# One two-tile output projection in place of two, with the turn of every engine in another order

## The edit

The output projection of both tiles becomes one job, M1: eight products of 256 columns over `oT` of both tiles, where M0 and M1 had eight of 128 columns each. It waits for both evictions of `oT`, and both evictions wait for it. It writes bank 0; M0 and M1 wrote bank 6. The jobs of TensorE and the calls of the other engines come in another order, with other banks and other ages (`AGE` and `FREED`, left out here, follow that order). Each turn now begins at xf, where it began at AV0.

```diff
--- before.py
+++ after.py
@@ -73,25 +73,25 @@
           "V1": "eV1", "B1": "mu1", "V0": "eV0", "T": "st", "z": "ez", "D0": "eD"}
 TURNS0 = max(AGE0.values()) + 1
 
-PE_JOBS = [("AV0", 2), ("PT1", 0), ("q0", 4), ("xnT", 6), ("qT0", 2), ("k0", 0), ("kT0", 6), ("AV1", 2), ("S0", 4),
-           ("q1", 2), ("qT1", 6), ("F0", 0), ("kT1", 4), ("F1", 1), ("F2", 7), ("S1", 2), ("k1", 4), ("M0", 6),
-           ("Y", 7), ("M1", 6), ("PT0", 0), ("V1", 2), ("xf", 7), ("V0", 0)]
...
-BANKS = {"AV": 2, "PT": 2, "q": 2, "xnT": 1, "qT": 2, "k": 2, "kT": 2, "S": 2, "F": 1, "M": 1, "Y": 1, "V": 2, "xf": 1}
+PE_JOBS = [("xf", 2), ("V1", 0), ("AV0", 6), ("PT1", 0), ("q0", 4), ("xnT", 2), ("qT0", 6), ("k0", 0), ("kT0", 2),
+           ("AV1", 6), ("S0", 4), ("q1", 6), ("qT1", 0), ("kT1", 2), ("k1", 4), ("F2", 1), ("S1", 2), ("F1", 7),
+           ("F0", 6), ("M1", 0), ("Y", 2), ("V0", 6), ("PT0", 4)]
...
+BANKS = {"xf": 1, "V": 2, "AV": 2, "PT": 2, "q": 2, "xnT": 1, "qT": 2, "k": 2, "kT": 2, "S": 2, "F": 1, "M": 1, "Y": 1}
 BANK_OF = dict(PE_JOBS)
...
-FIRST = ("q0", "k0", "V1")
...
+FIRST = ("q0", "k0", "V0")
 TURNS = max(AGE.values()) + 1
 LN_LAG = 2
 
@@ -530,7 +530,7 @@
                     waited = set()
                     for b in range(bank, bank + BANKS[name[:-1] if name[-1].isdigit() else name]):
                         user, i = holder(place, b)
-                        if user is None or user in waited or (name, user) == ("M1", "M0"):
+                        if user is None or user in waited:
                             continue
                         waited.add(user)
                         pe.wait_ge(done[FREED[user]], upto(i))
@@ -605,10 +605,12 @@
                                                                 v4[r, n, w, hp * HD:(hp + 1) * HD],
                                                                 pT[r, hp, w * WINDOW:(w + 1) * WINDOW], start=True, stop=True)
                     elif kind == "M":
-                        pe.wait_ge(done[f"evO{n}"], upto(i))
+                        for t in range(TPS):
+                            pe.wait_ge(done[f"evO{t}"], upto(i))
                         for c in range(NPAIR):
-                            last = nc.tensor.matmul(ps[:, n * P:(n + 1) * P], cur[:, C_WO + c * DIM:C_WO + (c + 1) * DIM],
-                                                    oT[:, n, c, :], start=(c == 0), stop=(c == NPAIR - 1))
+                            last = nc.tensor.matmul(ps[:, 0:SEQ].rearrange("p (t n) -> p t n", t=TPS),
+                                                    cur[:, C_WO + c * DIM:C_WO + (c + 1) * DIM],
+                                                    oT[:, :, c, :], start=(c == 0), stop=(c == NPAIR - 1))
                     elif kind == "xf":
                         pe.wait_ge(done["xm"], upto(i))
                         last = transposes(ps, [xmT[:, t * P:(t + 1) * P] for t in range(TPS)])
@@ -792,7 +794,7 @@
                     if step.on(name):
                         i = step.instance(name)
                         act.wait_ge(done[f"AV{t}"], upto(i))
-                        act.wait_ge(done[f"M{t}"], upto(i - 1))
+                        act.wait_ge(done["M1"], upto(i - 1))
                         nc.scalar.activation(oT[:, t], psum[:, BANK_OF[f"AV{t}"] // 2, :].rearrange("p (c n) -> p c n", n=P),
                                              ACT.Copy).then_inc(done[name], 1)
 
@@ -843,7 +845,6 @@
                         if in_place():
                             act.sem_inc(stepped["outputs"], 1)
                             return
-                        act.wait_ge(done["M0"], upto(step.instance("wm") - 1))
                         act.wait_ge(done["M1"], upto(step.instance("wm") - 1))
                         nc.scalar.activation(cur[:, C_WO:C_W1], stage[:, C_WO:C_W1], ACT.Copy).then_inc(stepped["outputs"], 1)
                         act.wait_ge(stepped["outputs"], upto(step.layer))
@@ -901,20 +902,24 @@
                         nc.scalar.activation(gel[0:rows, c, :], banks[0:rows, BANK_OF[f"F{c}"], SEQ:2 * SEQ], ACT.Gelu,
                                              bias=cur[0:rows, C_F + 2 + c:C_F + 3 + c]).then_inc(done[name], 1)
 
+                queries(1)
+                keys(1)
+                exponentials(0)
+                act.preload_act_table_set(GELU_SET)
+                square(1, 1)
+                gelu(2)
                 gelu(1)
+                query_weights()
                 gelu(0)
-                gelu(2)
                 act.preload_act_table_set(EXP_SET)
+                exponentials(1)
+                key_weights()
                 ffn_weights()
-                query_weights()
-                square(1, 1)
-                key_weights()
-                exponentials(1)
+                output_weights()
+                values(0)
+                result_weights()
                 weights(0)
-                output_weights()
-                result_weights()
                 values(1)
-                values(0)
                 guesses()
                 outputs(0)
                 centred()
@@ -924,13 +929,9 @@
                 queries(0)
                 square(0, 1)
                 keys(0)
+                value_weights()
                 outputs(1)
-                value_weights()
                 square(1, 0)
-                queries(1)
-                exponentials(0)
-                act.preload_act_table_set(GELU_SET)
-                keys(1)
 
             turns(act, turn)
 
@@ -1209,15 +1210,19 @@
                                                                  ALU.add, ALU.add)
                         ins.then_inc(done["ya"], 1)
 
+                rotary_table()
+                rotate(0, 0)
+                square_sums(0, 0)
+                rotate(0, 1)
                 square_sums(0, 1)
                 scores(0)
                 rotate(1, 0)
+                square_sums(1, 0)
                 denominators(0)
-                square_sums(1, 0)
+                scores(1)
+                gated(2)
                 gated(1)
                 gated(0)
-                gated(2)
-                scores(1)
                 rotate(1, 1)
                 result()
                 square_sums(1, 1)
@@ -1226,10 +1231,6 @@
                 layer_stats()
                 clamped()
                 roots()
-                rotary_table()
-                rotate(0, 0)
-                square_sums(0, 0)
-                rotate(0, 1)
                 chain_back()
 
             turns(dve, turn)
@@ -1325,14 +1326,6 @@
                         nc.gpsimd.tensor_tensor(prob[:, t], prob[:, t], rden[:, t, :].unsqueeze(2).to_broadcast([P, HEADS, KEYS]),
                                                 ALU.mult).then_inc(done[name], 1)
 
-                half_sums(0, 1)
-                add(0, 0)
-                normalise(1, 1)
-                half_sums(1, 0)
-                add(0, 1)
-                weigh(0)
-                half_sums(1, 1)
-                add(1, 0)
                 add(1, 1)
                 weigh(1)
                 take()
@@ -1340,6 +1333,14 @@
                 normalise(0, 1)
                 half_sums(0, 0)
                 normalise(1, 0)
+                half_sums(0, 1)
+                normalise(1, 1)
+                add(0, 0)
+                half_sums(1, 0)
+                add(0, 1)
+                weigh(0)
+                half_sums(1, 1)
+                add(1, 0)
 
             turns(pool, turn)
 
```

More of the change, by code:

```diff
@@ L74 @@
 TURNS0 = max(AGE0.values()) + 1
-PE_JOBS = [("AV0", 2), ("PT1", 0), ("q0", 4), ("xnT", 6), ("qT0", 2), ("k0", 0), ("kT0", 6), ("AV1", 2), ("S0", 4),
-           ("q1", 2), ("qT1", 6), ("F0", 0), ("kT1", 4), ("F1", 1), ("F2", 7), ("S1", 2), ("k1", 4), ("M0", 6),
-           ("Y", 7), ("M1", 6), ("PT0", 0), ("V1", 2), ("xf", 7), ("V0", 0)]
-AGE = {"AV0": 2, "PT1": 2, "q0": 0, "xnT": 3, "qT0": 1, "k0": 0, "kT0": 1, "AV1": 2, "S0": 1, "q1": 0, "qT1": 1,
[8 rows of a table removed]
-BANKS = {"AV": 2, "PT": 2, "q": 2, "xnT": 1, "qT": 2, "k": 2, "kT": 2, "S": 2, "F": 1, "M": 1, "Y": 1, "V": 2, "xf": 1}
-BANK_OF = dict(PE_JOBS)
[L90 to L93, removed]
-FIRST = ("q0", "k0", "V1")
+PE_JOBS = [("xf", 2), ("V1", 0), ("AV0", 6), ("PT1", 0), ("q0", 4), ("xnT", 2), ("qT0", 6), ("k0", 0), ("kT0", 2),
+           ("AV1", 6), ("S0", 4), ("q1", 6), ("qT1", 0), ("kT1", 2), ("k1", 4), ("F2", 1), ("S1", 2), ("F1", 7),
+           ("F0", 6), ("M1", 0), ("Y", 2), ("V0", 6), ("PT0", 4)]
+AGE = {"xf": 3, "V1": 1, "AV0": 2, "PT1": 2, "q0": 0, "xnT": 3, "qT0": 1, "k0": 0, "kT0": 1, "AV1": 2, "S0": 1,
[8 rows of a table added]
+BANKS = {"xf": 1, "V": 2, "AV": 2, "PT": 2, "q": 2, "xnT": 1, "qT": 2, "k": 2, "kT": 2, "S": 2, "F": 1, "M": 1, "Y": 1}
+BANK_OF = dict(PE_JOBS)
+FREED = {"xf": "xn", "V1": "evv1", "AV0": "evO0", "PT1": "evp1", "q0": "rq0", "xnT": "evxn", "qT0": "evq0",
+         "k0": "rk0", "kT0": "evk0", "AV1": "evO1", "S0": "ms0", "q1": "rq1", "qT1": "evq1", "kT1": "evk1",
```

(3 more changed lines are left out.)

## The program it belongs to

```python
x = hidden_states                                   # (8, 256, 128)
x = layernorm(x + taylor_attention(x))              # first stage, not touched by the change
y = x
for i in range(6):                                  # the layers: everything below is in the turns
    s = shift_tokens(y)
    q, k, v = split(s @ Wqkv[i])                    # 128 -> 3 * 1024, 16 heads of 64
    q, k = rotary(l2norm(q) * qs, l2norm(k) * ksc)
    p = softmax(8 * q @ window(k).T + mask)         # windows of 32, each sees 64 keys
    a = p @ window(v)
    y = a.reshape(256, 1024) @ Wo[i] + y            # the output projection
    s = shift_tokens(y)
    hg = (layernorm(s) * g + b) @ W1[i] + b1
    u, gate = split(hg)                             # 341 each
    y = u * gelu(gate) @ W2[i] + b2 + y
x = layernorm(x + y)
```

## Baseline

| | before |
|---|---|
| median of three | 1892.01 us |
| the profiled execution: its own time | 1895.7 us |
| its span in the trace | 1893.9 us |
| mean granted TensorE clock | 0.983 |
| TensorE matmuls busy | 1784.0 us (94%) |
| TensorE weight loads busy | 1303.5 us (69%) |
| VectorE busy | 1350.3 us (71%) |
| GpSimd busy | 1269.5 us (67%) |
| ScalarE busy | 1147.6 us (61%) |
| share of TensorE in the chain that ended last | 78% |

### Profiler output for the unedited kernel

How to read it: one execution, slowest core, us unless ns; L and a number is a source line. 1 busy time by engine, 2 the same in 40 slices (tenths; PEclk the granted TensorE clock), 3 DMA queues, 4 the chain that set the end, 5 groups by cost and what they waited for, 6 DMA issues and landing times.

```text
span 1893.9 us, 76848 instructions
## 1 busy us (share of the span) xinstructions
PE 1784.0 (94%) x32960; PEld 1303.5 (69%) x32960; DVE 1350.3 (71%) x2080; ACT 1147.6 (61%) x1419; POOL 1269.5 (67%) x740
## 2 busy tenths in 40 slices
PE   8999788899999999999999999999999999999984
PEld 5777445667777777777777777777777777777763
DVE  4566666667877777777777777777777777777754
ACT  5444355556666666666667665666666576666652
POOL 0000287678787787878787787878788787877840
PEclk9999989999999999999999999999999999999997
DMA  3000012232213141222323122321312322131310
GB/s 134 1 0 1 1 44 72 58 102 61 64 46 80 42 141 43 65 60 52 115 59 84 42 71 54 114 70 42 83 42 75 108 59 67 45 81 42 81 46 23
DMA packets 67911, 116.84 MB, mean 62 GB/s; under 512 B 14304, under 2 KB 19552, under 8 KB 66272
## 3 DMA queue, kind: packets, MB, share of 16 engines
q1 hardware_dynamic: 67808, 115.66, 22.6%
HBM read 20.18 MB, written 1.05 MB: 11 GB/s over the span
## 4 chain that ended last, share of the span: by engine, by line
PE 78%; ACT 8%; issue 7%; POOL 4%; DVE 1%; SPq 0%; DMA 0%; ACTq 0%; POOLq 0%; DVEq 0%
PE psum L564 26%; PE psum L394 11%; PE psum L604 9%; PE psum L610 8%; PE psum L585 8%; PE psum L628 3%; ACT kTs L772 3%; PE psum L492 2%; ACT qTs L762 2%; PE psum L576 2%; POOL t L1298 2%; PE psum L471 2%; PE psum L622 2%; PE psum L459 2%; ACT L932 1%
## 5 line engine op out<-in xcount | busy, mean ns | idle before, releaser
L564 PE MATMUL psum<-cur,xs 128*128 128x512 f32 x1152 | 562.5, 612 | 8.5 <-DVE t L1106 3.7
L1298 POOL TENSOR_TENSOR t<-t 128x1024 f32<-128x1024 f32 x192 | 451.8, 2364 | 0.0
L1319 POOL TENSOR_TENSOR t<-t,nrm 128x1024 f32<-128x1024 f32 x192 | 365.7, 1916 | 85.1 <-DVE shift L1140 85.1
L1308 POOL TENSOR_TENSOR sums<-sq 128x512 f32<-128x512 f32 x192 | 245.4, 1278 | 211.2 <-ACT sq L744 211.2
L1104 DVE TENSOR_TENSOR t<-psum,rot_l 128x1024 f32<-128x1024 f32 x192 | 234.7, 1223 | 204.0 <-PE psum L394 154.5
L744 ACT ACTIVATE sq<-psum 128x1024 f32<-128x1024 f32 x192 | 196.8, 1025 | 248.1 <-PE psum L564 244.6
L564 PEld LDWEIGHTS psum<-cur,xs 128*128 128x128 f32 x1152 | 199.5, 193 | 165.5 <-issue 150.4
L1106 DVE TENSOR_TENSOR t<-psum,rot_l 128x1024 f32<-128x1024 f32 x192 | 233.3, 1215 | 0.0
L604 PEld LDWEIGHTS psum<-pT,v 64*64 64x64 f32 x12288 | 188.6, 135 | 50.3 <-issue 50.3
L394 PEld LDWEIGHTS psum<-ident,t 128*128 128x128 f32 x1536 | 177.6, 142 | 64.7 <-issue 58.1
L1325 POOL TENSOR_TENSOR prob<-prob,rden 128x1024 f32<-128x1024 f32 x96 | 182.5, 1901 | 52.3 <-DVE rden L1161 52.2
(11 more groups left out here) (111 smaller groups left out, 2502.8 us busy)
## 6 DMA issues: line engine op xcount, KB each, us to landing
v<-v_sb SPq DMA_DIRECT2D x576, 128.0 KB, 2.4
v<-v_sb SPq DMA_DIRECT2D x288, 64.0 KB, 2.0
stage<-weights SPq DMA_DIRECT2D x5, 1561.5 KB, 8.0
stage<-weights SPq DMA_DIRECT2D x5, 1024.0 KB, 5.0
cur<-weights SPq DMA_DIRECT2D x1, 1561.5 KB, 10.1
cur<-weights SPq DMA_DIRECT2D x1, 1024.0 KB, 7.7
out<-x_state SPq DMA_DIRECT2D x2, 512.0 KB, 3.2
x_state<-x SPq DMA_DIRECT2D x1, 896.0 KB, 8.7
```

Source lines behind the costliest of these rows:

```text
L564: last = nc.tensor.matmul(pair[:, c:c + BANK], xs[:, n * P:(n + 1) * P], cur[:, at + c:at + c + BANK], start=True, stop=True)
L1298: nc.gpsimd.tensor_tensor(t1[:, t, half, :], t1[:, t, half, :], t2[:, half, :], ALU.add)\
L1308: nc.gpsimd.tensor_tensor(sums[:, half], src[:, :, 0, :], src[:, :, 1, :], ALU.add).then_inc(done[name], 1)
L1319: nc.gpsimd.tensor_tensor(r, r, n, ALU.mult).then_inc(done[name], 1)
```

## Expected

The prediction took TensorE to bound the turns, busy nearly all the time. It summed 1892 - 37 (waits for the keys gone) + 15 (chain behind Y) = 1870 us, between 1853 and 1896.

## Timing with the edit

Faster: a run takes 1.8% less time than it did.

| | before | after |
|---|---|---|
| median | 1892.25 us (1889.65 to 1894.96, 4 runs) | 1858.45 us (1857.56 to 1859.97, 4 runs) |
| ratio after to before | | 0.9821, 95% interval 0.9806 to 0.9837 |
| span of the profiled execution | 1893.9 us | 1855.8 us |

The account below looks back on a forecast made before the run.

Parts of the forecast that it names:

- S1's wait goes: At TensorE's scores S1, the wait for the keys' eviction, 0.77 us a turn, 48 times, 37.1 us in all, should go.
- part of the credit to TensorE's order: On TensorE, k1 and one F now stand between kT1 and S1, given beside the earlier keys' eviction as reason.
- The wider projection brings nothing: In the output projection, time goes by columns and weight loads are hidden: 3.9 us either way, so no gain by itself.
- A part comes back through the chain behind Y: VectorE's chain after Y needs 10.2 us against 9.7: new wait at xf, V1 or qT0, 0.3 to 0.5 us a turn, about 15 us.
- The forecast's 22 us for the turns: Over the turns, 37 us of S1's waits gone less about 15 us back through the chain behind Y.

## Review

### Why the prediction came out right, and which of its terms were off

The forecast was 1870 us, and 1858.45 us was measured. Its direction and its two mechanisms hold: a wait for the keys goes, and a part comes back through a chain behind Y. One of its reasons and three of its sizes were off, and the sizes partly cancelled, so that the total lies as near as it does in part by luck.

**The main cause of the gain** of 34 us is the place of one call on ScalarE. In the kernel before, ScalarE evicted the keys of the second tile behind an exponential (1.06 us) and a table load (1.28 us), and TensorE's scores S1 waited for them in each of the 48 turns. With that one call moved ahead of the two, and nothing else of the change, the old kernel fell from 1893.5 to 1837.1 us; with that one call moved back, and all else of the change kept, the new kernel rose from 1858.5 to 1925.7 us.

On the table load the Trainium skill (ScalarE: Activation LUTs, section "What ACT_TABLE_LOAD costs") names about 1.28 us for the load and 1.38 us more for a drain at each switch of sets. The trace agrees on the 1.28 us. It shows no drain there: the exponential ended at 1034.71, the load began at 1034.72 and ended at 1036.00, and the keys' eviction began at 1036.02; the measurement decides.

**S1's wait goes: right, its size too small.** The forecast took 37 us, the idle time in the table of waits. From the start of S1's mask products to the start of its scores a turn took 1.43 us before and 0.32 us after: 1.11 us, 52 us in 47 turns. Idle time starts only at the modelled end of the first mask product, 0.39 us behind its start, while the record of a second that needs no wait starts within 0.01 us of the first. So the 0.39 us belong to the wait as well: the second mask product started 1.13 us behind the first (1036.06 to 1037.19), of which 0.74 us show as idle. The forecast also gave part of the credit to TensorE's order, in which another product stands between the keys' transposes and S1. The runs don't bear that out: with that product there and the keys late, S1 cost 1.1 us more in an ordinary turn, and without it and the keys early S1 waited once in 48 turns, 0.9 us.

**The wider projection brings nothing: nearly right.** It brings 0.11 us a turn, from 3.56 to 3.45 us. The forecast had 3.9 us on both sides, from the records' whole durations, which overlap. With the narrow products put back into the new order the kernel took 1864.6 us, 4 us more by the ratios to the kernel before and 6 us more by the medians. Halving the weight loads, 29.6 us of busy time, is not what was gained, since they run beneath the matmuls.

The Trainium skill (TensorE: Matmul & The Clock Gate, section "Wait — 56ns, not 53.3ns?") has each of a row of back-to-back matmuls cost its columns at 2.4 GHz and about 2.5 ns more. If each record of a float32 product holds two such passes, the 16 wide records make 32 passes where the 32 narrow ones make 64, and the 32 passes fewer save an estimated 0.08 us a turn by it; the runs show 0.11 to 0.12 us.

**A part comes back through the chain behind Y: the mechanism right, the size too small.** The forecast set a chain of 10.2 us from VectorE's result to the transposes qT0 against 9.7 us of other work of TensorE (by its own rows that is 9.6), made 0.3 to 0.5 us a turn of it, and took the lower end, 15 us. Measured are 0.58 us a turn, in which the jobs behind PT0, xf and xnT wait: 27 us. The chain was read as it stood in the old order, where VectorE waited for Y in 4 of 48 turns; in the new one it waited in all 48, 0.61 us in the turn shown and 0.7 us in the median, with the square sums queued behind the result. With the square sums put into that pause, the three jobs took 0.87, 0.22 and 0.31 us again, as in the kernel before, and the kernel took 1830.7 us: 25 us less by the ratios to the kernel before. That is about what parts the whole change from the single moved call (1837.1 us), 23 us by the ratios.

**The start of the layers was left out.** 15 of the 38 us between the two profiles were won before the fifth xf, and the forecast had no term for them. They too come with the place of the keys' eviction: the fifth xf started at 453.8 us before and at 438.5 after, at 438.7 with the one call moved in the old order, and at 453.8 with it moved back in the new one. With the keys late in the first of the six layers alone, six waits of 0.98 to 1.84 us and 7.3 us in all, the new kernel took 1872.9 us, 14 us more. A part of the 15 us is TensorE's clock: between 300 and 410 us the granted clock was 0.94 before and 1.00 after, an estimated 6.6 us, and 0.96 with the keys late in the first layer. But with the one call moved in the old order it was 0.98, so the clock can fall without that wait, and what lowers it is open.

In sum, of the profile's 38 us: 22 between the fifth and the last turn, where S1 gave 1.11, the width 0.11, and the chain took 0.58 and smaller shifts 0.13 us a turn; 15 in the start; and under one at the end. The forecast's 22 us for the turns came out, but by luck, as the difference of two terms that were both too small. The runs of single edits close to it: 56 us for the moved call, less 25 for the chain, and 4 to 6 for the width make 35 to 37 us, where the whole change measured 34.

### What to carry to other kernels

Ask of each wait of the bounding engine what the releasing engine did just before; here two instructions that nothing waited for so urgently stood ahead of the one that all did, and moving one call beat a new order of four engines. Take a wait's size from start to start, against a turn or a job of the same kind that doesn't wait, and not from the idle time alone. When a job is moved later, follow the chain behind it on the other engines, and put into the pause that arises what stands behind it in the same queue and is ready.

### What the runs showed that I had not expected

- Short waits cost more than themselves in the first turns: six waits of S1 in the first layer, 7.3 us in all, cost 14 us. Pauses inside the scores grew by 3.4 us with them, and the granted clock over 300 to 410 us fell from 1.00 to 0.96.
- The granted clock fell for a few microseconds behind such pauses. Where S1 waited 0.74 us and its scores then paused for 1.73 us, the following product ran at the lower level, 2.96 us for 1.98. It also fell behind pauses of 1.65 to 2.03 us with no wait for the keys ahead of them, and it stayed up behind a wait of 0.98 and a pause of 2.43 us. Why is open.
- In the first turns the scores stop for 0.5 to 2.4 us with no releaser in the profile (9.5 us in 9 times in the changed kernel, 12.9 with the keys late in the first layer). What they wait for wasn't tried.
